# GpSimd adds two probability blocks for the row sums; keys copied by VectorE in the opening; last values ahead of the slots' turning

## What was changed

In steps 0 to 6 GpSimd adds the exponentials of the blocks `OFF` and `DIAG1` into a new buffer `pairs`, in two halves of eight heads, and the second row-sum pass of TensorE reads this buffer once instead of both blocks. ScalarE's first exponential of a step now waits for GpSimd's additions of the step before. In the first two sequences the keys of the first attention are turned ahead of the queries and VectorE copies them out of PSUM, where ScalarE did so. In the opening steps the second half of a row-maxima turning (`nm1`) stands behind the turning of values, and the copy of the turned input (`turned_xb`) ahead of two exponentials. In the last step the turning of the first slots (`xg0`) stands behind the wide sums and the last values. In step 6 GpSimd divides the values of sequence 6 before it loads the slots, where it did so behind the load. The scratch for dynamic DMAs is 4096 bytes where it was 8192.

```diff
@@ -82,15 +82,17 @@
 TURNED_A = ["qT0", "qT1", "kT"]
-OPENING = {FIRST + 1: [(FIRST + 1, x) for x in AM[:8] + ["nm0", "ax"] + AM[8:] + ["qkv", "nm1", "av0"] + TURNED_A]
+KEYS_FIRST = ["kT", "qT0", "qT1"]
+OPENING = {FIRST: [(FIRST, x) for x in ["ax", "qkv"] + KEYS_FIRST],
+           FIRST + 1: [(FIRST + 1, x) for x in AM[:8] + ["nm0", "ax"] + AM[8:] + ["qkv", "nm1", "av0"] + KEYS_FIRST]
            + [(FIRST + 2, x) for x in AM[:8] + ["nm0"]] + [(FIRST + 1, "av1")]
-           + [(FIRST + 2, x) for x in ["ax", "qkv"] + AM[8:] + ["nm1"]],
+           + [(FIRST + 2, x) for x in ["ax", "qkv"] + AM[8:]],
            NB - 2: [(NB - 2, x) for x in ["bm0", "bm1", "bv0", "bm2", "bm3", "bv1", "sm0", "cnt0", "bm4", "bm5", "bm6", "bm7", "bv2"]
...
            NB - 1: [(NB - 2, "xfT"), (NB - 1, "bv0"), (NB - 2, "lg"), (NB - 1, "bv1"), (NB - 1, "ws00"), (NB - 1, "ws01"),
-                    (NB - 1, "bv2"), (NB, "xg0"), (NB - 1, "ws10"), (NB - 1, "ws11"), (NB - 1, "bv3"),
+                    (NB - 1, "bv2"), (NB - 1, "ws10"), (NB - 1, "ws11"), (NB - 1, "bv3"), (NB, "xg0"),
                     (NB - 1, "bo0"), (NB - 1, "bo1"), (NB, "bo0"), (NB, "bo1")],
-           FIRST + 2: [(FIRST + 2, x) for x in ["tv0", "tv1", "ot0", "ot1", "ao0", "ao1"] + TURNED_A + ["av0", "bx"]]
+           FIRST + 2: [(FIRST + 2, x) for x in ["tv0", "tv1", "nm1", "ot0", "ot1", "ao0", "ao1"] + TURNED_A + ["av0", "bx"]]
            + [(FIRST + 3, x) for x in AM[:4]] + [(FIRST + 2, x) for x in PROJECTED[:3]]
...
@@ -675,16 +679,38 @@
+            def divide(s):
+                pool.wait_ge(b_dma, 32 * s)
+                for k in range(HKV // 2):
+                    ins = nc.gpsimd.tensor_tensor(
+                        oT[:, k], pvb[(s - 1) % 2][:, k, :, :].rearrange("p t (g c) -> p t g c", g=G), oT[:, k],
+                        ALU.mult)
+                ins.then_inc(oT_in, 1)
+            def add_blocks(s):
+                if s:
+                    pool.wait_ge(full, RING.full(s - 1, "sm1"))
+                for half in range(2):
+                    pool.wait_ge(probs_b, E_B * s + NCH - 1 + half)
+                    heads = slice(8 * half, 8 * half + 8)
+                    nc.gpsimd.tensor_tensor(pairs[:, heads, :], pt_b(OFF)[:, heads, :], pt_b(DIAG1)[:, heads, :],
+                                            ALU.add).then_inc(pairs_in, 1)
+            def keep_tokens(m):
+                pool.wait_ge(xf_in, m + 1)
+                nc.gpsimd.tensor_copy(xf_all[:, NT * m:NT * (m + 1), :], xf[:, :, :]).then_inc(xfa_in, 1)
             for s in range(FIRST, NB):
...
                     split_weights()
-                if "TB" in on:
-                    pool.wait_ge(b_dma, 32 * s)
-                    for k in range(HKV // 2):
-                        ins = nc.gpsimd.tensor_tensor(
-                            oT[:, k], pvb[1 - u][:, k, :, :].rearrange("p t (g c) -> p t g c", g=G), oT[:, k], ALU.mult)
-                    ins.then_inc(oT_in, 1)
+                if "TB" in on and s < NB - 1:
+                    divide(s)
+                if "SB" in on and s < NB - 1:
+                    add_blocks(s)
                 if "PB" in on:
@@ -705,13 +731,14 @@
                     scatter(0, *PASSES[0], xf_all)
+                    keep_tokens(m)
+                    divide(s + 1)
                     load_slots(0)
...
                     keep_inputs(*PASSES[0], xf_all)
-                if "TB" in on:
-                    pool.wait_ge(xf_in, m + 1)
-                    nc.gpsimd.tensor_copy(xf_all[:, NT * m:NT * (m + 1), :], xf[:, :, :]).then_inc(xfa_in, 1)
+                if "TB" in on and s != ROUTED[0]:
+                    keep_tokens(m)
             lo, hi = PASSES[1]
@@ -876,6 +903,7 @@
...
+                pe.wait_ge(kz_in, s + AHEAD["PA"] + 1)
                 o = fill(s, "kT")
@@ -1056,12 +1084,13 @@
                 o = fill(s, f"sm{qt}")
-                blocks = [DIAG0] if qt == 0 else [OFF, DIAG1]
-                for j, kind in enumerate(blocks):
-                    for hk in range(HKV):
-                        mm = nc.tensor.matmul(o[RG * hk:RG * (hk + 1), :], ones_f[:, 0:RG],
-                                              pt_b(kind)[:, G * hk:G * (hk + 1), :], start=j == 0,
-                                              stop=j == len(blocks) - 1, tile_position=(0, RG * hk))
+                if qt == 1:
+                    pe.wait_ge(pairs_in, 2 * (s + 1))
+                p = pt_b(DIAG0) if qt == 0 else pairs
+                for hk in range(HKV):
+                    mm = nc.tensor.matmul(o[RG * hk:RG * (hk + 1), :], ones_f[:, 0:RG],
+                                          p[:, G * hk:G * (hk + 1), :], start=True, stop=True,
+                                          tile_position=(0, RG * hk))
                 mm.then_inc(full, 1)
@@ -1105,8 +1134,8 @@
                 values_a(s, 0)
+                turn_keys_a(s)
                 turn_queries_a(s)
-                turn_keys_a(s)
                 form_maxima_a(s + 1, 0, 4)
@@ -1115,13 +1144,13 @@
                 form_maxima_a(s + 1, 8, 12)
-                turn_maxima_a(s + 1, 1)
...
                 scores_a(s, 0)
+                turn_maxima_a(s, 1)
                 turn_out(s)
@@ -1179,10 +1208,10 @@
                 values(s, 2)
+                wide_weights(s, 1)
+                values(s, 3)
                 turn_slots(0, *GROUPS[0])
                 find_experts(0)
-                wide_weights(s, 1)
-                values(s, 3)
                 project_out(s, 0, 2)
@@ -1191,6 +1220,11 @@
                     pe.wait_ge(x0_in, 16)
+                    turn_input_a(s)
+                    project_a(s)
+                    turn_keys_a(s)
+                    turn_queries_a(s)
+                    return
                 if s == NB - 1:
@@ -1458,6 +1492,16 @@
+            def first_keys_a(s):
+                b = filled(dve, s, "kT")
+                if s == FIRST:
+                    dve.wait_ge(blocks_zero, 1)
+                for a in range(4):
+                    strip = slice(RG * a, RG * a + NROW + 1)
+                    ins = nc.vector.tensor_copy(keys_a(s + AHEAD["PA"])[strip, a, :], ps_r[strip, b, 0:KEYS])
+                ins.then_inc(free[b], 1)
             def normalise_a(s):
@@ -1611,6 +1655,7 @@
                 rotate_a(s)
+                first_keys_a(s)
                 maxima_a(s + 1, 0, 8)
@@ -1625,8 +1670,9 @@
                 normed(n, x1)
+                maxima_a(s + 1, 0, 1)
                 split_x(s)
-                maxima_a(s + 1, 0, 4)
+                maxima_a(s + 1, 1, 4)
                 rotate(s, 0, 0, 3)
@@ -2013,6 +2061,8 @@
                     act.wait_ge(sc_b, s * E_B + c + 1)
+                    if s and c == 0:
+                        act.wait_ge(pairs_in, 2 * s)
                     nc.scalar.activation(pt_b(kind)[:, 8 * half:8 * half + 8, :],
@@ -2055,8 +2105,6 @@
                 b = filled(act, s, "kT")
-                if s == FIRST:
-                    act.wait_ge(blocks_zero, 1)
                 for a in range(4):
@@ -2158,27 +2206,27 @@
                 take_values_a(s, 0)
-                turned_qk_a(s)
+                turned_a(s, "qT", queries_a(s + AHEAD["PA"]))
                 exp_a(s, 4)
...
                 turned_x(s + 1, "ax", xT_a)
-                negate_a(s + 1, 1)
...
                 act.wait_ge(zeroed, 6)
+                negate_a(s, 1)
                 take_turned(s)
...
                 take_values_a(s, 0)
+                turned_xb(s)
                 exp_a(s, 2)
                 exp_a(s, 3)
-                turned_xb(s)
                 exp_a(s, 4)
@@ -2199,8 +2247,8 @@
                 take_values(s, 2)
+                take_values(s, 3)
                 take_slots(0, GROUPS[0][1])
-                take_values(s, 3)
                 inverse_root(root_t, var_t, ln_t, r0_t, NB - 1)
@@ -2269,6 +2317,7 @@
                     turned_a(s, "qT", queries_a(s + AHEAD["PA"]))
+                if "PA" in on and s > FIRST:
                     turned_keys_a(s)
...
```

More of the change, by code:

```diff
@@ L319, in build @@
         smb = sb("smb", [P, NT, 512])
+        pairs = sb("pairs", [P, H, P])
         flat2 = sb("flat2", [P, E * HID])
@@ L429, in build @@
         v_in = sem("v_in")
+        pairs_in = sem("pairs_in")
         hi_in = sem("hi_in")
@@ L2338 @@
     from concourse.bass_utils import run_bass_kernel_spmd
-    nc = bacc.Bacc("TRN2", target_bir_lowering=False, num_devices=1, dynamic_dma_scratch_size=8192)
+    nc = bacc.Bacc("TRN2", target_bir_lowering=False, num_devices=1, dynamic_dma_scratch_size=4096)
     arrays, args = {}, []
```

## The computation

```python
# first layer: causal attention, 16 query heads of 8 channels, one key/value head, rotary
q = rope((x @ Wq + bq).reshape(B, T, 16, 8)); k = rope(x @ Wk + bk); v = x @ Wv + bv
att = softmax(where(causal, -inf, q @ k.T / sqrt(8)))
x = layernorm(x + (att @ v) @ Wo + bo)
# second layer: causal attention, 16 query heads, 4 key/value heads of 64 channels, rotary
xn = rmsnorm(x, g1)
p = softmax(where(causal, q @ k.T / sqrt(64), -inf))     # row sums of exp(...) divide the values
h = x + (p @ v) @ wo
# mixture of 8 experts, top 2, 256 places per expert; tokens without a place keep their input
xf = rmsnorm(h, g2)
vals, idx = top_k(xf @ router_w + router_b, 2); scores = softmax(vals)
y = (gelu(xf @ w2[e] * (xf @ w1[e]))) @ w3[e]
out = layernorm(x + h + sum(where(kept, y, xf) * scores))
```

## The kernel as it stood

| | |
|---|---|
| time before, median of 3 runs | 517.18 us (514.31 to 521.91) |
| the profiled execution's own time, its span | 516.08 us, 514.3 us |
| mean granted clock of TensorE | 0.952 |
| busy: PE, PEld, DVE | 440.0 us (86%), 258.5 us (50%), 361.5 us (70%) |
| busy: ACT, POOL | 236.9 us (46%), 166.7 us (32%) |
| chain that ended last | PE 61%, DVE 19%, ACT 7%, DMA 5%, issue 5%, POOL 3% |
| 120 to 375 us (steady steps) | PE busy 247.62 us of 255, DVE 199.24, POOL 76.24, clock 1.00 |
| 418 to 434 us (end of the last step) | PE busy 13.56 us of 16, clock 0.89 |
| splitting of the biases on DVE in the opening | 10.60 to 13.92 us |
| one row-sum pass over one block, over two blocks (in the chain) | 0.99 us, 1.85 us |

### One profiled run, no edit

One profiled execution on the slowest core, in us unless ns is written; L12 is line 12 of the kernel. 1 busy time (PEld: TensorE's weight loads), 2 busy tenths in 40 slices (PEclk: granted clock), 3 DMA queues, 4 the chain that ended last, 5 costly groups with the idle time before them and its releaser, 6 DMA issues.

```text
span 514.3 us, 8714 instructions
## 1 busy us (share of the span) xinstructions
PE 440.0 (86%) x3133; PEld 258.5 (50%) x3133; DVE 361.5 (70%) x1014; ACT 236.9 (46%) x448; POOL 166.7 (32%) x210
## 2 busy tenths in 40 slices
PE   2766797699999999999999999989888969889930
PEld 1433445455455646565564656546444437556620
DVE  3526497886886797689679868856985636765785
ACT  1252624286276438527743952754243330535432
POOL 6212250240141324313132431403503665052541
PEclk9988788799999999999999999999999998999975
DMA  6600000000003000300300030030080162023224
GB/s 201 219 1 2 2 3 1 1 3 1 1 4 85 2 3 13 73 3 4 83 2 4 3 83 2 3 84 1 9 236 7 47 177 83 1 67 115 66 68 102
DMA packets 19049, 23.94 MB, mean 47 GB/s; under 512 B 2455, under 2 KB 15327, under 8 KB 18111
## 3 DMA queue, kind: packets, MB, share of 16 engines
q1 hardware_dynamic: 15260, 18.27, 13.2%
q0 software_dynamic: 1648, 4.07, 2.9%
q10 hardware_dynamic: 2098, 1.05, 0.7%
HBM read 16.79 MB, written 6.28 MB: 45 GB/s over the span
## 4 chain that ended last, share of the span: by engine, by line
PE 61%; DVE 19%; ACT 7%; DMA 5%; issue 5%; POOL 3%; ACTq 1%; POOLq 0%; DVEq 0%
PE ps_r L1049 7%; PE ps_r L1074 6%; PE ps_st L1013 5%; PE ps_r L922 4%; PE ps_r L818 4%; PE ps_st L1321 4%; PE ps_r L899 4%; PE ps_r L1062 3%; DVE rmax_a L1409 3%; DMA xs_dram<-x_all,sidx 3%; ACT pt L2016 2%; PE ps_r L754 2%; PE ps_r L1341 2%; DVE qbuf L1550 2%; PE ps_st L784 2%
## 5 line engine op out<-in xcount | busy, mean ns | idle before, releaser
L646 POOL TENSOR_TENSOR qkr<-qkr,prod 128x512 f32<-128x512 f32 (+1 forms) x48 | 52.5, 1098 | 159.7 <-DVE prod L1538 159.5
L1409 DVE TENSOR_REDUCE rmax_a<-ps_r 128x2 f32<-128x512 f32 (+1 forms) x96 | 62.1, 684 | 35.7 <-PE ps_r L899 35.7
L1409 DVE TENSOR_REDUCE rmax<-ps_r 128x2 f32<-128x512 f32 (+1 forms) x96 | 62.4, 683 | 18.8 <-PE ps_r L1028 14.3
L2016 ACT ACTIVATE pt<-ps_st 128x1024 f32<-128x1024 f32 x48 | 47.0, 1020 | 26.9 <-PE ps_st L1013 26.9
L685 POOL TENSOR_TENSOR oT<-pvb,oT 128x1024 f32<-128x1024 f32 x14 | 33.0, 2376 | 69.8 <-DMA oT<-inv_dram 69.8
L2007 ACT ACTIVATE pt<-ps_st 128x1024 f32<-128x1024 f32 x48 | 46.5, 1024 | 16.2 <-PE ps_st L802 16.0
L2100 ACT ACTIVATE pvb<-ps_r 128x512 f32<-128x512 f32 x32 | 19.0, 596 | 66.8 <-PE ps_r L1049 66.4
L1049 PE MATMUL ps_r<-pt,vb 128*64 128x512 f32 x192 | 48.2, 609 | 0.8 <-ACT pt L2016 0.5
L899 PE MATMUL ps_r<-kq_a 128*128 128x512 f32 x84 | 35.9, 482 | 4.8 <-ACT kq_a L2062 2.5
L1013 PE MATMUL ps_st<-qbuf,kbuf 64*128 64x512 f32 x288 | 39.8, 408 | 0.0
L754 PE MATMUL ps_r<-cbt 128*128 128x256 bf16 (+1 forms) x96 | 30.7, 320 | 0.0
(11 more groups left out here) (256 smaller groups left out, 911.0 us busy)
## 6 DMA issues: line engine op xcount, KB each, us to landing
oT<-inv_dram SPq DMA_DIRECT2D x14, 512.0 KB, 6.1
xs_dram<-pvb SPq DMA_DIRECT2D x1, 2048.0 KB
pt<-in_L_ffn_w SPq DMA_DIRECT2D x2, 1024.0 KB, 7.7
ys_dram<-qkr SPq DMA_DIRECT2D x14, 128.0 KB, 1.8
qkr<-xs_dram POOLq DMA_DIRECT2D x4, 256.0 KB, 3.7
x_all<-in_L_attn_x ACTq DMA_DIRECT2D x1, 896.0 KB, 6.5
pvb<-xs_dram POOLq DMA_DIRECT2D x3, 256.0 KB, 4.4
out<-x_all SPq DMA_DIRECT2D x1, 640.0 KB, 3.8
```

The costliest lines, as they stand in the source:

```text
L646: nc.gpsimd.tensor_tensor(part, part, prod[:, (3 * t + i) % 2, 0:w], ALU.add).then_inc(add_in, 1)
L1409: nc.vector.tensor_reduce(heads_of(i), ps_r[:, b, :].rearrange("p (h k) -> p h k", h=4 if i < 4 else 2), AX.X, ALU.max).then_inc(free[b], 1)
L2016: nc.scalar.activation(pt_b(kind)[:, 8 * half:8 * half + 8, :], ps_st[:, c % 2, :, :].rearrange("p b (h t) -> p (b h) t", h=4), ACT.Exp, s ...
```

## Expected

From 120 us on, TensorE and VectorE were taken to bound the kernel in turn, with little slack. Gains of 1.4 + 4.4 + 2.6 = 8.4 us led from 517.2 to 509 us, range 502.5 to 514.5 in 8 of 10 cases.

## Measured

The edit cost 2.5% of the run time.

The changed kernel takes 530.49 us (median of four runs, 527.88 to 533.11). The kernel before takes 517.21 us (median of four runs, 514.31 to 521.91). The ratio is 1.0248, with a 95% interval of 1.0156 to 1.034: it is slower by about 13 us, where 8 us less had been forecast. Medians here are of all runs of a kernel, and the ratios leave out one slow run, of 540.25 us, in the third experiment.

The account below looks back on a forecast made before the run.

Parts of the forecast that it names:

- the additions fit where GpSimd is idle for 12 us: Each step, before the rotary additions: GpSimd's two new additions, about 2.35 us each, fit into its 12 us of idle time.
- the strongest way to a slower kernel: GpSimd's additions slow VectorE's SBUF operations every step, division delays slots beyond covering work: 519 us; slower by over 2% 0.03.
- The halved row sums: Second row-sum pass, seven steps: about 0.95 us less PE each, mostly turned into waiting; 0.2 us a step, 1.4 us gained.
- The last step: Wide sums and last values run during TensorE's wait for the slots; projection starts near 425 instead of 429.41, 4.4 us gained.
- the cover: Last step: 5.5 us of PE work cover the delay of about 2 us that GpSimd's division gives the slots.
- The opening: Savings of 1.5, 1.1 and 1.3 us, against first maxima 1.3 us later behind the bias splitting: net 2.6 us gained.

Follow-up runs that it names:

- the third experiment: Kernel before with GpSimd's additions alone, changed so that TensorE sums both blocks itself and never waits for GpSimd: 530.89 us, ratio 1.0243 to the kernel before.

## Afterwards

### Why the prediction was wrong

**The main cause.** GpSimd's new additions make VectorE's operations between SBUF tiles wait. Each step has two additions of 128x1024 fp32, 2.35 us each. VectorE's operations that normalise the first layer's output (`x_all`, its scaled copy `xn`, or the small ones ahead of them) fall into that time and last up to 2.46 us in place of 0.34, so DVE is busy 4.0 us longer in a step. TensorE, whose next work is to turn `xn`, used up its slack of 2.4 us and then stood for 1.6 us or more. A steady step grew from 45.46 to 47.92 us, and the stretch from step 0 to the first scatter by 20.8 us. Without the additions the changed kernel took 510.9 us in place of 530.5; the additions alone took the kernel before from 516.5 to 536.4 us; cut into pieces of 128x128 they cost almost nothing, 512.5 us for the whole change.

Of the 20.8 us, 16 to 18 belong to the additions: the same stretch took 283.6 us before, 299.9 with the additions alone, 286.1 with the whole change but the additions, and 304.4 with all of it. The rest goes with a lower granted clock in single steps, and its cause is not shown.

The Trainium skill, "SBUF — State Buffer", section "Who interferes with whom", states the rule for such waits: VectorE's second pair of SBUF ports is GpSimd's only pair, whoever is first has it for the whole instruction, and the other is blocked fully and not slowed in part. By the page a `tensor_scalar` in a 2-port mode is affected, and so is any operation with two SBUF inputs beside a GpSimd instruction that reads SBUF; on this chip a `tensor_reduce` never is. The traces agree: `tensor_scalar` and the two-input operations lasted up to 2.46 and 2.33 us beside an addition, while reductions from PSUM beside GpSimd's division of the same size stayed at 0.68 us.

**The step that failed: "the additions fit where GpSimd is idle for 12 us".** The sum put their cost to the other engines at nothing, and the runs show 16 to 20 us: the additions alone made the kernel before 19.9 us slower, of which 16.3 stand in its steps. They did fit GpSimd's own schedule; in the kernel after, it still stands idle 7.3 us before the rotary additions. What was not looked at is what VectorE does in those microseconds. GpSimd's division of the same size was already in each step and held nobody in a steady step, since VectorE reduced score blocks from PSUM beside it. That told nothing of the next place in time, and in step 5 the trace before had a sign of the hold: beside the division an operation on 128x4 elements took 0.76 us in place of 0.15. The prediction did name this conflict, together with later slots, as the strongest way to a slower kernel, but priced both at 2 us over the time before (519 us, with a chance of 3% for slower by over 2%). From the rows it could have been estimated. Two additions of 2.35 us in front of `xn`, less the 2.4 us of slack that the turning of `xn` had (ready at 265.4, turned at 267.7), are 2.3 us in each of steps 1 to 5. In step 0, which has no slack, they are 4.7 us. Step 6 has no such turning. That makes some 16 us. A step at full clock grew by 2.46 us, and the additions alone lengthened the stretch by 16.3 us.

**What was not foreseen: the clock.** In step 0 TensorE waited 5.1 us for `xn`, where it had waited 1.1, and then ran at 0.51 of full speed; the values' pass took 3.5 us where it needs 1.9. In steps 1 and 4 the clock fell to between 0.57 and 0.76 for some 4 us behind a wait of 1.6 us, and they grew by 4.0 us each; in steps 2 and 3 the same wait left it at 1.00, and they grew by 2.5. With the additions alone, steps 1 and 4 kept the full clock and grew by 2.5 us too. So a lower clock is some 3 us of the 20.8 in these two steps; why it fell in two of the four is not shown.

**The halved row sums: 1.4 us forecast, nothing measured.** The forecast let 0.2 us a step through of the 0.9 us that TensorE saves, as the rest turns into waiting for banks. The waiting is there, and it takes all: with the large additions running, a step lasts 47.91 us with the short pass and 47.92 us with the full one. With the additions in pieces and the short pass it lasts 45.6 to 46.0 us, without additions and with the full pass 45.45. Behind the short pass TensorE stands 0.5 and 0.3 us for banks that VectorE must empty, and VectorE is the later of the two there.

**The last step: 4.4 us forecast, 4.0 measured.** The forecast was for running the wide sums and last values while the slots are still under way, and it held: between the first scatter and the last projection 25.4 to 26.7 us pass in the three profiles with the new order, 28.7 to 32.7 in the three with the old one. Only the cover was not complete. The forecast had the slots delayed by 2 us behind that work; they came 3.0 us later (24.7 us after the first scatter in place of 21.7), and TensorE still waits 0.7 us for them.

**The opening: 2.6 us forecast, 4.2 measured.** The same opening differed by 2.5 us between two kernels that have it unchanged, so the surplus is within what chance gives. The biases, split behind the key copy, delay the first maxima by 0.4 us and not by 1.3. GpSimd, no longer disturbed by VectorE's splitting, finishes the keys 1.0 us earlier (its copies of 128x64 took 0.42 in place of 0.79 us for two), and the splitting, no longer beside GpSimd's work, takes 2.7 in place of 3.3 us. The copy of the turned input came 4.7 us earlier (58.06 in place of 62.76 us), where 2.9 us come from `xn` and its turning being earlier and the rest from standing ahead of two exponentials.

### What to carry to other kernels

Before work is given to an idle GpSimd, read what VectorE does in those microseconds: a `tensor_scalar` between SBUF tiles and operations with two SBUF inputs wait for the whole GpSimd instruction, reductions and sums that read PSUM did not. If the work must go there, cut it into short instructions, so that one wait is at most one piece (about 0.45 us here in place of 2.35), or place it beside VectorE's work on PSUM. Here even that brought nothing: with the additions in pieces the kernel took 512.5 us, and 510.9 without them, which their spreads do not tell apart. A saving on the engine that looks busiest is worth nothing where the next bank is freed by another engine that has no gap.

### What the runs showed of the hardware

- A GpSimd instruction holds a VectorE operation until it ends, whatever the size of that operation: in step 5 of the changed kernel an operation on 128x4 elements lasted 2.27 us in place of 0.16, beside GpSimd's division.
- Cutting one GpSimd addition of 128x1024 (2.35 us) into eight of 128x128 raised the sum to about 3.6 us, and yet the changed kernel became 18 us faster.
- The hold works both ways: GpSimd's `tensor_tensor` on 128x64 took 0.60 us beside VectorE's bias splitting and 0.32 us while VectorE rested.
- TensorE's granted clock was 0.51 after a wait of 5.1 us, where it is 1.00 in the same stage of the kernel before, behind a wait of 1.1 us. Behind four waits of 1.6 us it fell twice, to between 0.57 and 0.76, and stayed at 1.00 twice.
